# Another order of loads, table load and constants at the start; statistics of x in PSUM; later tiles normed beside heads 1 and 2

### Which function is being tuned?

```python
def attention(k, v, q, ssm_kernel, D):                  # k = v = ctx, q = layernorm(x)
    kv = einsum('bhil,bhjl->bijhl', k_, v_)             # 8 x 8 products per head and position
    y = causal_convolution(kv, ssm_kernel)              # along l, 256 long, by FFT in the reference
    out = y + kv * D
    return einsum('bijhl,bhil->bjhl', out, q_)

def experts(x, Wr, Wg, Wu, Wd):
    w, idx = top_2(softmax(x @ Wr)); w = w / w.sum()
    return sum over experts i of w_i * ((silu(x @ Wg[i]) * (x @ Wu[i])) @ Wd[i])

x = x + attention(ctx, ctx, layernorm(x), ssm_kernel, D)
x = x + experts(layernorm(x), Wr, Wg, Wu, Wd)
```

### What does the change do?

The filter's two small loads go from ScalarE's queue to the head of SyncE's, the first two tiles of ctx from ScalarE's queue to GpSimd's, ahead of its constants, and tiles 4 to 7 of x behind them. The Sqrt table is loaded before the first copy. Mean, variance and root of the first norm are kept in PSUM (norm_ps), with other steps to the reciprocal root; tiles 0 and 1 of the query are now written by ScalarE too. Statistics of tiles 4 to 7 and the variance of tiles 2 to 7 are taken beside head 1, their norm beside head 2, and the copy of flip into fw and the first query logits each come one head later. TensorE runs its clock-keeping matmuls right after the first transposes, and convolutions 0 to 3 stand ahead of the router's. The sum of head 14 is VectorE's instead of GpSimd's, and the splits of the weights follow other heads.

```diff
-    POOL_SUMS = (13, 14)
+    POOL_SUMS = (13,)
...
+        norm_ps = TA[:, 1, 2 * CW + 2 * E:2 * CW + 2 * E + 5 * B]
+        mv_ps = norm_ps[:, 0:2 * B].rearrange("p (b s) -> p b s", s=2)
+        var_ps, root_ps, step_ps = (norm_ps[:, i * B:(i + 1) * B] for i in (2, 3, 4))
...
+            sp.dma_start(flt[:], ssm).then_inc(s_flt, 16)
+            sp.dma_start(skip_sb[:], skip.rearrange("(h a) -> h a", a=1)).then_inc(s_flt, 16)
             load_tiles(X, x, s_x, 0)
             load_tiles(X, x, s_x, 1)
-            load_tiles(C, ctx, s_ctx, 1)
             sp.wait_ge(s_kpd, 16)
             load_toep(0)
             load_toep(1)
+            load_tiles(C, ctx, s_ctx, 1)
             load_raw(sp, slice(0, 1), RAW[0])
...
-            load_after = {6: 3, 8: 4, 10: 5, 12: 6, 14: 7}
+            load_after = {5: 3, 7: 4, 9: 5, 11: 6, 13: 7}
...
+            for n in range(2):
+                pool.dma_start(C[:, n, :], tile_rows(ctx, n)).then_inc(s_ctx[0], 16)
             nc.gpsimd.memset(kpad[:, L:L + P], 0.0).then_inc(s_kpz, 1)
...
-            for g in (2, 3):
-                for n in (2 * g, 2 * g + 1):
-                    pool.dma_start(X[:, n, :], tile_rows(x, n)).then_inc(s_x[g], 16)
...
             nc.gpsimd.tensor_scalar(iota_bp[:], iota_bp[:], SNAP, None, ALU.add).then_inc(s_const, 1)
+            for g in (2, 3):
+                for n in (2 * g, 2 * g + 1):
+                    pool.dma_start(X[:, n, :], tile_rows(x, n)).then_inc(s_x[g], 16)
...
-            split_after = {4: 0, 5: 1, 7: 2, 9: 3, 11: 4, 13: 5, 15: 6}
+            split_after = {4: 0, 5: 1, 6: 2, 8: 3, 10: 4, 12: 5, 14: 6}
...
-            for e in range(len(split_after), E):
-                split_lo(e, RAW[e])
             for n, h in enumerate(POOL_SUMS):
...
+            for e in range(len(split_after), E):
+                split_lo(e, RAW[e])
...
-            act.dma_start(flt[:], ssm).then_inc(s_flt, 16)
-            act.dma_start(skip_sb[:], skip.rearrange("(h a) -> h a", a=1)).then_inc(s_flt, 16)
-            for n in range(2):
-                act.dma_start(C[:, n, :], tile_rows(ctx, n)).then_inc(s_ctx[0], 16)
+            act.wait_ge(s_warm, 1)
+            nc.scalar.activation(warm[:, 1:2], warm[:, 0:1], ACT.Sqrt)
             act.wait_ge(s_flt, 2 * 16)
...
-            act.wait_ge(s_warm, 1)
-            nc.scalar.activation(warm[:, 1:2], warm[:, 0:1], ACT.Sqrt)
...
+            evacuate_k(0)
             take_root(0)
-            evacuate_k(0)
+            query(PAIR[0])
             evacuate_q(0)
+            wrap(1, 2)
             evacuate_k(1)
-            wrap(1, 2)
-            take_root(1)
             wrap(3)
             split_hi(0)
+            take_root(1)
             wrap(4)
             query(PAIR[1])
             split_hi(1)
-            wrap(5)
             query(PAIR[2])
             evacuate_q(1)
+            wrap(5)
             split_hi(2)
+            evacuate_k(2)
             wrap(6)
-            evacuate_k(2)
+            query(PAIR[3])
             wrap(7)
-            query(PAIR[3])
             evacuate_q(2)
...
+            def first_variance(tiles):
+                for b in range(tiles.start, tiles.stop):
+                    last = nc.vector.bn_aggr(mv_ps[:, b, :], stats[:, b, :])
+                step(last)
+                nc.vector.tensor_scalar(var_ps[:, tiles], mv_ps[:, tiles, 1], EPS, None, ALU.add).then_inc(s_var, 1)
...
             def first_norm(tiles, root_n):
...
+                dve.wait_ge(s_root, root_n + 1)
+                step(nc.vector.reciprocal(newton[:, tiles], root_ps[:, tiles]))
+                step(tt(step_ps[:, tiles], var_ps[:, tiles], newton[:, tiles], ALU.mult))
+                step(nc.vector.scalar_tensor_tensor(step_ps[:, tiles], step_ps[:, tiles], -0.5, newton[:, tiles],
+                                                    ALU.mult, ALU.mult))
+                step(nc.vector.scalar_tensor_tensor(rstd[0][:, tiles], step_ps[:, tiles], 1.5, newton[:, tiles],
+                                                    ALU.add, ALU.mult))
+                nc.vector.scalar_tensor_tensor(shift[:, tiles], mv_ps[:, tiles, 0], -1.0, rstd[0][:, tiles], ALU.mult,
+                                               ALU.mult).then_inc(s_qshift, 1)
+                tt(std[:, tiles], var_ps[:, tiles], rstd[0][:, tiles], ALU.mult).then_inc(s_std, 1)
...
             settle(statistics(PAIR[0]))
-            settle(aggregate(PAIR[0], 0))
-            variance(PAIR[0], 0)
-            for n in reciprocal_root(PAIR[0], 0, 0):
-                settle(n)
-            query(PAIR[0])
+            first_variance(PAIR[0])
+            first_norm(PAIR[0], 0)
             dve.wait_ge(s_kT, 1)
             step(products(nc.vector, 0, 0))
...
-            for g in range(1, NG):
-                dve.wait_ge(s_x[g], 2 * 16)
-                n = statistics(PAIR[g])
-            settle(n)
-            settle(aggregate(slice(2, B), 0))
-            variance(slice(2, B), 0)
+            dve.wait_ge(s_x[1], 2 * 16)
+            statistics(PAIR[1])
...
                 if h == 1:
-                    for n in reciprocal_root(slice(2, B), 0, 1):
-                        settle(n)
-                    nc.vector.scalar_tensor_tensor(shift[:, 2:B], mv[0][:, 2:B, 0], -1.0, rstd[0][:, 2:B], ALU.mult,
-                                                   ALU.mult).then_inc(s_qshift, 1)
-                    step(tt(std[:], var[0][:], rstd[0][:], ALU.mult))
+                    for g in (2, 3):
+                        dve.wait_ge(s_x[g], 2 * 16)
+                        n = statistics(PAIR[g])
+                    settle(n)
+                    first_variance(slice(2, B))
                 if h == 2:
+                    first_norm(slice(2, B), 1)
+                if h == 3:
                     nc.vector.tensor_copy(fw[:, E:CW], flip).then_inc(s_fw, 1)
-                if h == 3:
+                if h == 4:
                     query_logits(0)
...
             transpose_c(0)
+            keep_clock(Z1[:, 1, :], CLOCK_C)
             pe.wait_ge(s_const, 2)
             pe.wait_ge(s_wr, 16)
...
             transpose_q(0)
+            convolve(0)
             transpose_c(1)
-            keep_clock(Z1[:, 1, :], CLOCK_C)
-            convolve(0, 1)
+            convolve(1, 2, 3)
             pe.wait_ge(s_wrc, 1)
             begin(0)
-            convolve(2)
             transpose_q(1)
-            convolve(3)
             transpose_c(2)
+            convolve(4)
             transpose_q(2)
-            convolve(4, 5)
+            convolve(5)
             pe.wait_ge(s_fw, 1)
             add_attention(0)
```

More of the change, by code:

```diff
@@ L129, in xattn_moe_kernel @@
         stats = sb("stats", [P, B, 6])
-        mv = [sb(f"mv{i}", [P, B, 2]) for i in range(2)]
-        var = [sb(f"var{i}", [P, B]) for i in range(2)]
+        mv = sb("mv", [P, B, 2])
+        var = sb("var", [P, B])
         rstd = [sb(f"rstd{i}", [P, B]) for i in range(2)]
@@ L217, in xattn_moe_kernel @@
         s_const = sem("s_const")
-        s_q = sem("s_q")
         s_tr = sem("s_tr")
@@ L248, in xattn_moe_kernel @@
         s_qshift = sem("s_qshift")
+        s_std = sem("s_std")
         s_qa = sem("s_qa")
@@ L494, in take_root @@
                 act.wait_ge(s_var, n + 1)
-                nc.scalar.activation(root[:, roots[n]], var[n // 2 and 1][:, roots[n]], ACT.Sqrt).then_inc(s_root, 1)
+                to, of = (root_ps, var_ps) if n < 2 else (root, var)
+                nc.scalar.activation(to[:, roots[n]], of[:, roots[n]], ACT.Sqrt).then_inc(s_root, 1)
             def evacuate_k(g):
@@ L525, in query @@
             def query(tiles):
-                act.wait_ge(s_qshift, 1)
+                act.wait_ge(s_qshift, 2 if tiles.start else 1)
                 for b in range(tiles.start, tiles.stop):
@@ L561, in _ @@
             split_hi(6)
-            wrap(14, 15)
+            wrap(14)
             split_hi(7)
+            wrap(15)
             take_root(2)
@@ L637, in statistics, with aggregate @@
                 return mark(last)
-            def aggregate(tiles, n):
+            def aggregate(tiles):
                 for b in range(tiles.start, tiles.stop):
-                    last = nc.vector.bn_aggr(mv[n][:, b, :], stats[:, b, :])
+                    last = nc.vector.bn_aggr(mv[:, b, :], stats[:, b, :])
                 return mark(last)
-            def variance(tiles, n):
-                nc.vector.tensor_scalar(var[n][:, tiles], mv[n][:, tiles, 1], EPS, None, ALU.add).then_inc(s_var, 1)
@@ L647, in reciprocal_root, with variance @@
-            def reciprocal_root(tiles, n, root_n):
+            def variance(tiles):
+                nc.vector.tensor_scalar(var[:, tiles], mv[:, tiles, 1], EPS, None, ALU.add).then_inc(s_var, 1)
+            def reciprocal_root(tiles, root_n):
                 dve.wait_ge(s_root, root_n + 1)
-                yield mark(nc.vector.reciprocal(rstd[n][:, tiles], root[:, tiles]))
```

(44 more changed lines are left out.)

### Where does the old version spend its time?

How to read it: one execution, slowest core, us unless ns; L and a number is a source line. 1 busy time by engine, 2 the same in 40 slices (tenths; PEclk the granted TensorE clock), 3 DMA queues, 4 the chain that set the end, 5 groups by cost and what they waited for, 6 DMA issues and landing times.

```text
span 163.6 us, 2686 instructions
## 1 busy us (share of the span) xinstructions
PE 126.2 (77%) x663; PEld 89.8 (55%) x664; DVE 102.3 (63%) x280; ACT 72.6 (44%) x166; POOL 102.6 (63%) x103
## 2 busy tenths in 40 slices
PE   4379949999999997500989999999999999970000
PEld 1174614656656654400627888988889888850000
DVE  0683899799999999587974544444544445320372
ACT  2637329894654310056502554655456555550000
POOL 7853856999999999200087477777777764452000
PEclk9956996999999999655579999999999999996555
DMA  4949955164665500005123312333323351012885
GB/s 115 279 84 335 346 164 196 32 177 122 216 192 125 203 0 0 4 28 168 62 64 92 104 64 96 114 96 110 100 96 99 99 116 68 34 64 84 270 312 167
DMA packets 17752, 20.86 MB, mean 128 GB/s; under 512 B 2288, under 2 KB 16144, under 8 KB 17744
## 3 DMA queue, kind: packets, MB, share of 16 engines
q1 hardware_dynamic: 14112, 13.37, 26.7%
q0 software_dynamic: 2400, 6.56, 13.5%
q10 hardware_dynamic: 1232, 0.84, 1.7%
HBM read 15.62 MB, written 5.14 MB: 127 GB/s over the span
## 4 chain that ended last, share of the span: by engine, by line
PE 63%; DVE 14%; DMA 7%; POOL 5%; issue 4%; ACT 3%; SPq 1%; POOLq 0%
PE x_banks L1074 7%; PE x_banks L1075 7%; PE x_banks L1076 7%; PE Z L956 6%; PE Z L958 5%; PE Z L957 5%; DMA oT<-choice_rows 3%; PE Z L1074 3%; PE Z L1076 3%; PE Z L1109 3%; PE Z L1075 3%; PE x_banks L1088 3%; PE x_banks L981 3%; DVE terms L629 3%; PE x_banks L923 3%
## 5 line engine op out<-in xcount | busy, mean ns | idle before, releaser
L453 POOL DMA_INDIRECT terms<-xn_rows,src_tok x23 | 22.9, 996 | 21.4 <-DVE src_tok L632 14.7
L471 POOL DMA_INDIRECT choice_rows<-terms,dst_row x23 | 22.7, 986 | 14.5 <-ACT terms L601 9.6
L425 POOL TENSOR_TENSOR w_lo<-w_raw,w_hi 128x1536 fp32r<-128x1536 f32 x8 | 27.6, 3460 | 3.0 <-ACT w_hi L518 3.0
L629 DVE TENSOR_TENSOR terms<-Z,qx 128x640 f32<-128x640 f32 (+1 forms) x32 | 20.5, 688 | 5.0 <-PE Z L958 4.8
L304 POOL TENSOR_TENSOR kv<-kx 128x640 f32<-128x640 f32 x15 | 18.6, 1260 | 5.5 <-PE Z L958 3.3
L629 DVE TENSOR_TENSOR C<-x_banks,C 128x256 f32<-128x256 f32 x23 | 9.8, 424 | 19.0 <-ACT C L587 19.0
L1074 PE MATMUL x_banks<-w_hi,xh 128*128 x46 | 20.0, 434 | 0.0
L1076 PE MATMUL x_banks<-w_hi,xl 128*128 x46 | 18.2, 396 | 0.0
L1075 PE MATMUL x_banks<-w_lo,xh 128*128 x46 | 18.2, 395 | 0.0
L629 DVE TENSOR_TENSOR xl<-x_banks,xh 128x256 fp32r<-128x256 f32 x23 | 9.8, 424 | 13.4 <-ACT xh L581 13.4
L587 ACT ACTIVATE C<-x_banks 128x256 f32<-128x256 f32 x23 | 8.8, 384 | 19.3 <-PE x_banks L1076 19.3
(11 more groups left out here) (151 smaller groups left out, 251.9 us busy)
## 6 DMA issues: line engine op xcount, KB each, us to landing
toep<-kpad SPq DMA_DIRECT2D x16, 128.0 KB, 4.3
w_raw<-in_L_ffn_Wg SPq DMA_DIRECT2D x8, 256.0 KB, 4.2
w_raw<-in_L_ffn_Wu SPq DMA_DIRECT2D x8, 256.0 KB, 4.4
w_raw<-in_L_ffn_Wd SPq DMA_DIRECT2D x8, 256.0 KB, 4.9
xn_rows<-Q SPq DMA_DIRECT2D x4, 256.0 KB, 2.1
C<-choice_rows SPq DMA_DIRECT2D x4, 256.0 KB, 4.4
oT<-choice_rows SPq DMA_DIRECT2D x4, 256.0 KB, 5.5
C<-in_ctx SPq DMA_DIRECT2D x6, 128.0 KB, 4.4
```

The costliest lines, as they stand in the source:

```text
L425: nc.gpsimd.tensor_tensor(w_lo[:, e, :], w_raw[:, s, :], w_hi_f[:, e, :], ALU.subtract).then_inc(s_lo, 1)
L453: pool.indirect_dma_start(rows[:, k % 4, :], None, xn_d, bass.IndirectOffsetOnAxis(ap=src_tok[:, k:k + 1], axis=0)).then_inc(s_gath[k % 4] ...
L471: pool.indirect_dma_start(y_d, bass.IndirectOffsetOnAxis(ap=dst_row[:, n:n + 1], axis=0), ys[:, n % 4, :], None).then_inc(s_scat[n % 4], 16)
L629: return nc.vector.tensor_tensor(dst, a, b, op)
```

### How fast was the old version?

| | before |
|---|---|
| median of the runs | 163.89 us (163.68 to 163.95) |
| the profiled execution: its own time | 165.64 us |
| its span in the profile | 163.6 us |
| PE / DVE / ACT / POOL busy | 126.2 / 102.3 / 72.6 / 102.6 us |
| mean granted clock of TensorE | 0.87 |

### Did it help?

The changed kernel takes 168.23 us (median of 4 runs, 166.67 to 168.56), the kernel before 163.91 us (4 runs, 163.68 to 163.95): 1.02 times as long, 95% interval 1.0142 to 1.0259, which is 2.3 to 4.2 us. It is slower, where 161.3 us was forecast; the medians lie 4.3 us apart. The profiled execution took 167.99 us, its span is 165.9 us; the profiled one of before took 165.64 us, 1.7 us above its median, so the two traces differ by only 2.3 us. The last experiment takes a second profile of before for that reason.

The account below looks back on a forecast made before the run. VectorE was taken to bound the kernel from 33 us to the last head; -1.5 - 4.0 - 0.6 - 0.8 + 2.1 + 1.2 + 1.0 = -2.6 us gave 161.3 us, range 159.3 to 163.6.

Parts of the forecast that it names:

- VectorE sets the pace: From 33 us until the last head: VectorE, busy 15.69 of 16.00 us, takes heads one after another; routing awaits its last sum.
- A Toeplitz load and a first convolution earlier by 1.5 us: Kernel start: loading the table early brings Toeplitz loads and first convolution forward 1 to 2 us, counted as 1.5.
- 0.6 more from TensorE's order: Before head 0's convolution: clock matmuls and the second context pair's transposes no longer stand ahead, another 0.6 us gained.
- About 4 us of stalled norm steps go: First norm: VectorE's all-SBUF steps (3.29 and 1.18 us) stall beside GpSimd's w_lo; with the chain in PSUM about 4 us go.
- The statistics cost 2.1 us in VectorE's line: Head 1: statistics of four tiles move from idle time into VectorE's line, with aggregation and variance adding 2.1 us.
- 0.8 us of VectorE's idle time is filled: Between 25 and 33 us, behind convolutions at the slow clock: 0.8 us of VectorE's idle time is filled, a gain.
- The sum of head 14 costs 1.2 us: End of the heads: the sum returning from GpSimd adds 1.2 us to VectorE's line.
- VectorE's copy of flip: Copy into fw, both operands in SBUF, now amid dense w_lo work: up to 3.4 us lost, 1.0 counted.
- the way to slower: Flip copy meets a full w_lo (3.4 us), first convolution does not move: +1.9 us, 165.8 us; slower given 0.09.
- The sum.: Whole kernel: all gains and costs together give -2.6 us, with the expert blocks behind the routing unchanged in length.

### Why was the prediction wrong?

The main cause: GpSimd's subtractions of w_lo, the low parts of the experts' weights, were moved one head earlier, after heads 6, 8, 10, 12 and 14, while ScalarE kept writing the high parts w_hi that they need behind the wrap (its copy of part of the products) of the first of the two heads just made. GpSimd, busy for 16.00 us of the 16.00 from 33 to 49 us before, then stood idle 7.5 us in front of w_lo instead of 3.0; two heads took 6.5 and 8.1 us instead of 5.8; and each stall went on through products, wrap and convolution to VectorE. With only these places put back as before, the changed kernel took 161.7 us instead of 168.2; with only these places (and the last subtraction behind the sums) changed in the kernel before, it took 170.6 instead of 164.4. The traces put 3.9 us of that in the heads and 1.3 us to a VectorE step that stalled beside the last subtraction; the changed kernel has no such stall. With the places kept and only the w_hi writes moved one wrap earlier on ScalarE, the changed kernel took 162.2 us.

- **"VectorE sets the pace, so the time moves by what it starts earlier with, minus what is put into its line."** This is the step that failed. VectorE was busy 15.69 of 16.00 us from 33 to 49 us, but the same row of the profile showed GpSimd at 16.00 of 16.00. A lead on one engine passes to the end only if the other stays ahead, and GpSimd's order was part of the diff. The prediction used w_lo only as a neighbour that might stall VectorE and gave its new places no term. Their cost, from head 5's weighting to head 15's, was 5.9 us: 36.11 us in the changed kernel, 30.17 before, 29.92 with the places put back.
- **A Toeplitz load and a first convolution earlier by 1.5 us, and 0.6 more from TensorE's order.** Right in kind: the first convolution moved by 2.38 us (13.84 to 11.46). How that divides between the two is not shown. Only 1.46 of them reached the weighting of head 0 (16.98 to 15.52), since that convolution took 0.92 us longer: the granted clock was 0.59 on average while it ran, 0.77 before.
- **About 4 us of stalled norm steps go.** Right: 3.29 and 1.18 us became 0.17 each, beside a running w_lo. The Trainium skill, SBUF — State Buffer, section "SBUF: two separate sides", has VectorE's operations with two SBUF inputs (against a GpSimd operation that reads SBUF) or in a 2-port performance mode, and GpSimd's, hold the shared port pair each for its whole instruction. The trace agrees: the first of those steps ended as w_lo did (21.69 and 21.67 us). The prediction's wording, all operands in SBUF, was too wide: VectorE's sums, which read and write SBUF, took 1.21 us beside w_lo as elsewhere.
- **The statistics cost 2.1 us in VectorE's line.** Right: 1.40 us for four tiles, 0.52 for aggregation, 0.17 for the variance.
- **0.8 us of VectorE's idle time is filled.** About right: between head 2 and head 5 it waited for convolutions 1.39 us before and 0.74 us in the changed kernel.
- **The sum of head 14 costs 1.2 us.** About right: with that sum given back to GpSimd the changed kernel took 167.08 instead of 168.23 us, in executions that overlap, and its last attention matmuls started 1.08 us earlier. The spans differ by only 0.6 us, as the last w_lo, now later, stalled a VectorE step for 2.23 us.
- **VectorE's copy of flip (a 128x128 constant) might meet w_lo, 1.0 us counted, 3.4 in the way to slower.** It took 0.22 us at 24.41, w_lo began at 24.67: nothing was lost, by a quarter of a microsecond. The slower outcome came another way than the one named.
- **The sum.** With only the subtractions' places as before, the changed kernel took 161.74 us, 2.6 less than the 164.38 of the kernel before beside it and as much as the sum of the terms. That it fits so well is partly luck: the 1.0 us for the copy was not paid, and the last attention matmuls took 1.0 us more in that profile, at half the granted clock, than in the second profile of the kernel before. The other terms were about right; the one missing, 5.9 us, was larger than their sum.

### What carries over to other kernels?

When two engines are full in the same stretch, work out a schedule for both before calling one of them the pace: a gain ahead of the stretch lasts only as long as the other's lead. When a diff moves a producer or a consumer in one engine's order, lay the orders of all engines that share the data side by side and look for a loop; here products, wrap, w_hi, w_lo and the next products were one chain over two engines, though nothing but the order of writing tied w_hi to the wrap. Moving the w_hi writes one wrap ahead on ScalarE undid 4.9 us of it, without touching GpSimd.

### What did the runs show of the hardware?

Two small steps of a norm, on VectorE with two inputs in SBUF, took 3.29 and 1.18 us beside GpSimd's full-width operations, and 0.17 us each with an input in PSUM. A step of the same size with one SBUF input and a constant took 2.22 and 2.23 us beside the last w_lo where that stood behind two sums, and 0.17 us in the five other profiles, where nothing of w_lo ran beside it; VectorE's sums took 1.21 us beside w_lo as without it. A copy of 128x128 in SBUF took 0.22 us where it ran just ahead of w_lo. The same eight matmuls of 128x136 took 1.19 us at a granted clock of 1.00 (2.4 GHz) and 2.18 us at 0.50 (1.2 GHz), after VectorE's last sums had kept TensorE idle for 2.70 us in both profiles of the kernel before, once at either level. With the w_hi writes moved ahead they ran at the upper level after 3.70 us of idle time, with the splits' places put back at the lower one after 3.71. After 2.25 us of idle time they took 1.20 us with only the splits' new places in the kernel before. So how long TensorE had been idle did not settle which level it got. The two profiles of the kernel before differ by 1.0 us for this alone, and comparing with the later of them changed the loss read from the spans from 2.3 to 4.1 us. What settled the level in each case stays open.
